# Row statistics split over two engines, later sums on GpSimd, and transfers spread out in a linear-attention and channel-mixing kernel

### What is the reference?

```python
# x: [8, 8192, 1024], per core [8192, 1024]; 16 heads of 64, F = 64
def attn(x):                       # x is the layernorm of the input
    q, k, v = heads(x @ Wq + bq), heads(x @ Wk + bk), heads(x @ Wv + bv)
    qp = relu(q @ rw) + 1e-6       # per head
    kp = relu(k @ rw) + 1e-6
    kv = einsum('bhsf,bhsd->bhfd', kp, v)
    norm = einsum('bhsf,bhf->bhs', qp, kp.sum(axis=2))
    return merge(einsum('bhsf,bhfd->bhsd', qp, kv) / (norm + 1e-6)) @ Wo + bo
def ffn(x):                        # x is the layernorm again; x_prev is x one row up
    xr, xk = mu_r * x + (1 - mu_r) * x_prev, mu_k * x + (1 - mu_k) * x_prev
    return sigmoid(xr @ W_r) * (square(relu(xk @ W_k)) @ W_v)
x = x + layernorm(attn(layernorm(x)))
x = x + layernorm(ffn(layernorm(x)))
```

### Which lines change?

Tiles 4 and 5 get their statistics on VectorE, between its first four and its next four K units; ScalarE keeps tiles 6 and 7, and writes their variance by one more small operation each. GpSimd's first sum waits until all 12 K units of the first step are clamped, and its request for the third `xt` tile comes ahead of the sums. From then on GpSimd asks for one `xt` tile in each step, where it asked for two in every second step. VectorE takes the statistics of tiles 16 to 19 in the second half of step 2 (places 4 to 7) instead of at places 0, 2, 4 and 6. The transfer of Wvf is requested after the four differences of the first block of h2 are formed, instead of when the last G unit is done, and so behind one `xt` tile and the scaling of the next block.

```diff
--- before.py
+++ after.py
@@ -26,7 +26,7 @@
     "wst4", "wst5", "wst6", "wst7", "wstB", "wstC", "wsum", "cen", "fold", "feA", "feD",
     "wal", "wrl", "wfl", "wvl", "bkx", "b1", "b1e", "b2", "b2e", "bos", "boc",
 
-    "xt0", "xt1", "xt2", "bst", "mvs", "xsm", "xss", "ngm", "lnA", "rs", "nmr", "rsw",
+    "xt0", "xt1", "xt2", "bst", "mvs", "xsm", "xss", "xvr", "ngm", "lnA", "rs", "nmr", "rsw",
     "pk", "kst", "kmx", "hm", "pG", "gac", "pkv", "kacc",
 
     "hi", "lo", "pS", "pC", "Sev", "kcol", "ksbd", "tmp", "kvz", "kvT",
@@ -672,10 +672,9 @@
                 if u >= NU:
                     return
                 v.wait_ge(*xload(u))
-                if 4 <= u < 12:
-                    v.wait_ge(sem["mvs"], min(u - 3, 4))
-                elif u >= 12:
-                    v.wait_ge(sem["mvs"], u - 7)
+                if u >= 4:
+                    v.wait_ge(sem["mvs"], u - 3 if u < 6 else min(u - 5, 6)
+                              if u < 10 else u - 5)
                 for h in range(2):
                     v.bn_stats(bst[:, u % 4, h, :],
                                xslot(u)[:, 512 * h:512 * h + 512]
@@ -685,7 +684,7 @@
 
                 if u >= NU:
                     return
-                v.wait_ge(sem["bst"], 2 * (u if u < 4 else u - 4) + 2)
+                v.wait_ge(sem["bst"], 2 * (u if u < 6 else u - 2) + 2)
                 v.bn_aggr(mv[:, u, :], bst[:, u % 4, :, :]
                           ).then_inc(sem["mvs"], 1)
 
@@ -693,8 +692,9 @@
 
                 if j >= NU // 4:
                     return
-                sl = slice(4 * j, 4 * j + 4)
-                v.wait_ge(sem["mvs"], 4 if j == 0 else 4 * j)
+                sl = slice(4 * j, 4 * j + 2 if j == 1 else 4 * j + 4)
+                v.wait_ge(sem["mvs"], 6 if j == 1 else 4 if j == 0
+                          else 4 * j + 2)
                 v.tensor_scalar(negm[:, sl], mv[:, sl, 0], -1.0, None, OP.mult
                                 ).then_inc(sem["ngm"], 1)
 
@@ -704,10 +704,9 @@
                     return
                 sl = slice(4 * j, 4 * j + 4)
                 v.wait_ge(sem["rs"], j + 1)
+                v.wait_ge(sem["ngm"], j + 1)
                 if j == 1:
-                    v.wait_ge(sem["xsm"], 4)
-                else:
-                    v.wait_ge(sem["ngm"], 1 if j == 0 else j)
+                    v.wait_ge(sem["xsm"], 2)
                 v.tensor_tensor(nmr[:, sl], negm[:, sl], rstd[:, sl], OP.mult
                                 ).then_inc(sem["nmr"], 1)
 
@@ -777,6 +776,10 @@
                 if t == 0:
                     x_nmr(0)
                 k_max(t)
+            for u in (4, 5):
+                x_stat(u)
+                x_mean(u)
+            x_neg(1)
             for t in range(4):
                 k_out(8 + t)
                 k_max(8 + t)
@@ -791,7 +794,9 @@
                         k_out(k_of(s, t))
                     if s == 1:
                         x_stat(8 + t)
-                    elif t % 2 == 0:
+                    elif s == 2 and t >= 4:
+                        x_stat(12 + t)
+                    elif s > 2 and t % 2 == 0:
                         x_stat(4 * (s + 2) + t // 2)
                     if s == 1 and t == 5:
                         x_nmr(2)
@@ -803,7 +808,9 @@
                         x_mean(8 + t)
                         if t == 3:
                             x_neg(2)
-                    elif t % 2 == 0:
+                    elif s == 2 and t >= 4:
+                        x_mean(12 + t)
+                    elif s > 2 and t % 2 == 0:
                         x_mean(4 * (s + 2) + t // 2)
                     g_out(8 * (s - 1) + t)
                     if t == 7:
@@ -1100,12 +1107,12 @@
                 if j >= NU // 4:
                     return
                 sl = slice(4 * j, 4 * j + 4)
+                sc.wait_ge(sem["mvs"], 6 if j == 1 else 4 if j == 0
+                           else 4 * j + 2)
                 if j == 1:
-                    sc.wait_ge(sem["xss"], 4)
-                else:
-                    sc.wait_ge(sem["mvs"], 4 if j == 0 else 4 * j)
+                    sc.wait_ge(sem["xvr"], 2)
                 sc.activation(rstd[:, sl], mv[:, sl, 1], AF.Ln,
-                              scale=1.0 / D if j == 1 else 1.0,
+                              scale=1.0,
                               bias=lneps[:, 0:1]
                               ).then_inc(sem["lnA"], 1)
                 sc.wait_ge(sem["lnA"], j + 1)
@@ -1116,16 +1123,19 @@
 
                 sc.wait_ge(*xload(u))
                 sc.wait_ge(sem["wsum"], 8)
-                if u > 4:
-                    sc.wait_ge(sem["xss"], u - 4)
+                if u > 6:
+                    sc.wait_ge(sem["xss"], u - 6)
                 sc.activation(junk[:, 1, :], xslot(u), AF.Copy,
                               scale=-1.0 / D, accum_out=negm[:, u:u + 1]
                               ).then_inc(sem["xsm"], 1)
-                sc.wait_ge(sem["xsm"], u - 3)
+                sc.wait_ge(sem["xsm"], u - 5)
                 sc.activation(junk[:, 1, :], xslot(u), AF.Square,
                               bias=negm[:, u:u + 1],
-                              accum_out=mv[:, u, 1:2]
+                              accum_out=ssx[:, u:u + 1]
                               ).then_inc(sem["xss"], 1)
+                sc.wait_ge(sem["xss"], u - 5)
+                sc.activation(mv[:, u, 1:2], ssx[:, u:u + 1], AF.Copy,
+                              scale=1.0 / D).then_inc(sem["xvr"], 1)
 
             def h_make(u):
 
@@ -1149,7 +1159,7 @@
             x_rstd(0)
             for u in range(4):
                 h_make(u)
-            for u in range(4, 8):
+            for u in (6, 7):
                 x_stat(u)
             x_rstd(1)
             for u in range(4, 8):
@@ -1405,18 +1415,17 @@
                 g.wait_ge(sem["pk"], 8 * i + (8 if i % 2 else 12))
                 xt_load(j % NT, XT[j % 3], "xt%d" % (j % 3))
 
+            g.wait_ge(sem["kmx"], 2)
+            xt_load(2, XT[2], "xt2")
+            g.wait_ge(sem["kmx"], 12)
             for k in (0, 1, 2, 3, 8, 9, 10, 11, 4, 5, 6, 7):
                 k_add(k)
-                if k == 1:
-                    xt_load(2, XT[2], "xt2")
             for s in range(1, NS):
                 for t in range(8):
                     if k_of(s, t) is not None:
                         k_add(k_of(s, t))
-                    if s % 2 == 1 and t == 4 and s + 2 < NT:
+                    if t == 4 and s + 2 <= NT:
                         xt_next(s + 2)
-                    if s % 2 == 1 and t == 7 and s + 3 <= NT:
-                        xt_next(s + 3)
                     if s == NS - 2 and t == 3:
                         g.wait_ge(sem["cen"], 24)
                         g.dma_start(boB[:, :], bo_h.partition_broadcast(128)
@@ -1439,15 +1448,16 @@
             for k in range(4):
                 g.wait_ge(sem["gac"], 8 * (NS - 1) + 2 * k + 2)
                 w_cast("wr", WR, "wrl", k)
-            g.wait_ge(sem["pG"], 8 * NS)
-            for k in range(4):
-                w_cast("wvf", WV, "wvl", k)
 
             g.wait_ge(sem["pq"], 8)
             xt_load(2, h1T, "xt1")
             g.wait_ge(sem["qn"], 8)
             for k in range(4):
                 h1_scale(1)(k)
+
+            g.wait_ge(sem["dd"], 4)
+            for k in range(4):
+                w_cast("wvf", WV, "wvl", k)
 
             for i in range(NT):
                 if i + 2 < NT:
```

### Where does the old version spend its time?

How to read it: one execution, slowest core, us unless ns; L and a number is a source line. 1 busy time by engine, 2 the same in 40 slices (tenths; PEclk the granted TensorE clock), 3 DMA queues, 4 the chain that set the end, 5 groups by cost and what they waited for, 6 DMA issues and landing times.

```text
span 1669.3 us, 25743 instructions; the slowest of 8 cores (1655.9 to 1669.3 us)
## 1 busy us (share of the span) xinstructions
PE 1607.6 (96%) x7676; PEld 745.2 (45%) x7676; DVE 1125.0 (67%) x1763; ACT 867.0 (52%) x1509; POOL 335.1 (20%) x286
## 2 busy tenths in 40 slices
PE   4879999999999899999999999999999999999996
PEld 2334444444444544444444444444444444444453
DVE  5856667777556756768577586765768567685783
ACT  3523122212105456657667576665757567575664
POOL 1423333333463022020210202012020220202000
PEclk9999999999999999999999999999999999999998
DMA  9785466654859324142432424234232442424212
GB/s 240 196 151 152 93 123 178 121 156 136 91 74 192 58 33 125 36 131 50 133 89 69 133 51 127 61 104 133 51 121 43 129 129 38 131 45 127 82 46 101
DMA packets 123384, 178.68 MB, mean 107 GB/s; under 512 B 81008, under 2 KB 81008, under 8 KB 123248
## 3 DMA queue, kind: packets, MB, share of 16 engines
q1 hardware_dynamic: 101280, 134.52, 26.1%
q0 software_dynamic: 13712, 42.47, 17.5%
q10 hardware_dynamic: 8256, 0.03, 0.4%
HBM read 168.58 MB, written 33.59 MB: 121 GB/s over the span
## 4 chain that ended last, share of the span: by engine, by line
PE 90%; DMA 3%; DVE 2%; issue 2%; ACT 2%; DVEq 0%; SPq 0%; ACTq 0%
PE PS L316 38%; PE PS L440 12%; PE PS L347 12%; PE PS L593 12%; PE PS L333 11%; PE PS L447 2%; DMA RX<-x 1%; PE PS L585 1%; DMA RST<-wkT 1%; DMA RT<-RKB 1%; DVE bst L680 1%; DVE RV L980 0%; ACT junk L1121 0%; ACT junk L1242 0%; PE PS L306 0%
## 5 line engine op out<-in xcount | busy, mean ns | idle before, releaser
L333 PE MATMUL PS<-RW,RT 128*128 128x512 bf16 x1024 | 243.0, 382 | 0.1
L316 PE MATMUL PS<-RST,RV 128*128 128x512 bf16 x1024 | 223.6, 379 | 1.6 <-DVE RV L980 1.6
L316 PE MATMUL PS<-RWC,RW 128*128 128x512 bf16 x1024 | 223.8, 379 | 0.7 <-DVE RYF L929 0.7
L898 DVE TENSOR_TENSOR RYF<-PS,boB 128x1024 f32<-128x1024 f32 x64 | 78.4, 1224 | 212.5 <-PE PS L316 210.8
L316 PE MATMUL PS<-RWO,RT 128*128 128x512 bf16 x1008 | 220.2, 379 | 0.0
L593 PE MATMUL PS<-RV,RST 128*128 128x512 bf16 x896 | 211.7, 379 | 0.0
L440 PE MATMUL PS<-RT,RWQ 128*128 128x512 bf16 x960 | 210.8, 379 | 0.9 <-DVE RV L749 0.9
L1374 POOL TENSOR_TENSOR RKA<-RKA,RYF 128x512 f32<-128x512 f32 x128 | 148.4, 1159 | 276.7 <-DVE RYF L734 275.1
L1389 POOL TENSOR_TENSOR RT<-RT,rB 128x1024 bf16<-128x1024 bf16 x60 | 126.5, 2132 | 336.2 <-DVE RYF L951 281.9
L316 PEld LDWEIGHTS PS<-RST,RV 128*128 128x128 bf16 x1024 | 100.1, 98 | 122.3 <-issue 2.0
L333 PEld LDWEIGHTS PS<-RW,RT 128*128 128x128 bf16 x1024 | 100.5, 99 | 121.3 <-issue 4.4
(11 more groups left out here) (132 smaller groups left out, 2048.4 us busy)
## 6 DMA issues: line engine op xcount, KB each, us to landing
RX<-x SPq DMA_DIRECT2D x128, 512.0 KB, 7.2
out<-RYF SPq DMA_DIRECT2D x64, 512.0 KB, 5.7
RT<-xt POOLq DMA_DIRECT2D x62, 512.0 KB, 8.0
RST<-wkT SPq DMA_DIRECT2D x8, 512.0 KB, 16.9
rB<-rsd SPq DMA_DIRECT2D x16, 256.0 KB, 3.1
boB<-wo SPq DMA_DIRECT2D x5, 512.0 KB, 3.5
boB<-wqT SPq DMA_DIRECT2D x4, 512.0 KB, 3.7
RWO<-wqT SPq DMA_DIRECT2D x4, 512.0 KB, 14.1
```

The source lines that it names most:

```text
L316: ins = pe.matmul(p[:, half * 512:(half + 1) * 512], lhs(kd), rhs(kd, half), start=(kd == 0), stop=(kd == NCH - 1))
L333: ins = pe.matmul(p, XT[j % 3][:, kd, i * 128:(i + 1) * 128], WP[:, kd, sl], start=(kd == 0), stop=(kd == NCH - 1))
L898: v.tensor_tensor(YF[:, s % 2, :], pair(s % 2), boB[:, :], OP.add).then_inc(sem["ye"], 1)
```

### What were the times without the change?

| what | value |
|---|---|
| time before, median of 3 | 1667.78 us (1667.71 to 1668.08) |
| profiled execution: its own time, span of its slowest core | 1670.83 us, 1669.3 us (core 3) |
| spans of the eight cores | 1655.9 to 1669.3 us |
| busy: TensorE, VectorE, ScalarE, GpSimd | 1607.6, 1125.0, 867.0, 335.1 us |
| chain of waits, TensorE's share | 90% |
| granted TensorE clock at 55 to 60, 60 to 65, 65 to 70 us | 1.00, 0.55, 0.76 |
| granted TensorE clock at 105 to 110, 110 to 115, 560 to 565 us | 0.83, 0.50, 0.50 |
| eight K matmuls in the chain at 68.38 us, at clock 1.00 soon after | 1.73 us |
| ScalarE's statistics of one tile in the chain (starts at 47.56, 50.14, 52.72 us) | 2.58 us each |
| VectorE's clamp of a K unit (line 734), at 40.35 us and at 41.41 us, as GpSimd adds | 0.29 us and 0.75 us |
| DMA busy share at 85 to 105 us; at 535 to 550 us; at 560 to 600 us | 0.94 to 1.14; 1.09 to 1.10; 0.03 |

### What was expected?

TensorE was taken to set the time nearly everywhere, so only its waits could pay: 6 + 9 + 6 = 21 us on this core, taken as 17 us, giving 1651 us, range 1643 to 1661.

### Did it help?

The kernel now needs 0.70% less time.

| | before | after |
|---|---|---|
| time, median | 1667.8 us | 1656.5 us (1655.15, 1656.47, 1658.05) |
| ratio, with its 95% interval | | 0.9930 (0.9916 to 0.9944) |
| profiled execution, span of its slowest core | 1669.3 us (core 3) | 1653.6 us (core 0) |
| spans of the eight cores | 1655.9 to 1669.3 us | 1644.9 to 1653.6 us |

Runs in which some cores show a lower granted clock than the others are left out of every median and ratio in this document, as the one at 1945.7 us after the change, with four cores at 0.83 to 0.84. The kernel is faster by about 11.5 us, or 0.7% (1667.8 against 1656.5 us); the two profiled executions lie further apart, by 15.7 us.

The account below looks back on a forecast made before the run.

Parts of the forecast that it names:

- reserve of 4 us: Sum of 21 us taken as 17 us, because other cores may have smaller waits and xt3 may come late for TensorE.
- First place: Start of the kernel: normalised tiles 4 us earlier, plus 2 to 3 us of half clock if the clock holds; 6 us.
- Second place: 80 to 112 us: one transposed tile a step and later statistics remove most stalls and half clock, 9 us of 11.
- strongest way to the other side: GpSimd's twelve sums delay the xt3 request; saved waits return there or as half clock, ending at 1672 us; slower 0.05.
- Third place: 543 to 560 us: without Wvf beside them, first h2 transposes take 5 to 6 us instead of 11.73; gain 6 us.

### Why the prediction held, and which step of it was mis-sized

The prediction gave 1651 us with a range of 1643 to 1661, from three places worth 6, 9 and 6 us on the slowest core, cut from 21 to 17 us for the other cores. The kernel took 1656.5 us: the direction and range held, and the gain was 11.5 us instead of 17. The term that was too large is the second, 9 us for the stretch behind 80 us, and with it the reserve of 4 us, too small for a new wait of 6.0 us and 2.7 us of half clock on the slowest core.

**The main cause.** The change takes several stalls of TensorE away and makes one. The gain is 5 to 6 us from the later transfer of the weight Wvf (moved alone, it took the kernel to 1662.2 us, 0.9966 of the time before, with an interval of 0.9952 to 0.9980) and, by subtraction, about as much from the first 150 us. What is missing is one new wait of TensorE for xt tile 3, the fourth of the transposed tiles of x. It is 3.5 to 6 us on seven of eight cores (in parts on core 7), followed on the slowest core by 2.7 us of half clock (3.57 and 2.62 us for eight matmuls that take 1.73 us each time). With the request for that tile moved ahead of GpSimd's held sums and nothing else touched, the kernel took 1648.2 us, 8.2 us less (about 7 by the ratios, 0.9889 against 0.9930). On the core without the wait in the changed kernel's own profile (core 6) the span was 1644.9 us, as on the slowest core with the request moved (1645.0).

**First place, waits at 55 us: right.** The prediction said that two tiles fewer for ScalarE and quicker clamps would bring the normalised tiles about 4 us earlier and keep the clock up. TensorE's wait for those tiles fell from 4.4 to 1.3 us, its 14th K unit (eight matmuls for one piece of kp) started 5.3 us earlier on the slowest core (61.9 to 56.6) and 4.6 us earlier on the median core, and the granted clock at 60 to 65 us was 1.00 where it had been 0.55. In the first step the clamps took 0.30 us on average with GpSimd silent and 0.57 us with its sums beside them, in two kernels that both ask for xt tile 3 early; the one with the sums held took 0.9889 of the time before, the one without 0.9919. The Trainium skill, "SBUF — State Buffer", section "SBUF: two separate sides", says that VectorE in a two-port mode and GpSimd take a shared pair of ports by an exclusive lock, so that the later one waits. The measured clamps agree with that, though no run shows in which mode a clamp works.

**Second place, 80 to 112 us: the cause of the old stalls was right, the size of the gain was not.** The prediction had one xt tile a step remove 9 of 11 us of stalls. The stalls for the late x tile did go (3.3 and 5.6 us of TensorE's waits are not in the profile after). But the stretch from the 14th K unit to the 25th G unit (the products of kp with the normalised tiles) only went from 89.4 to 84.2 us on the slowest cores, 5.2 us, where the 9 us and the 2 to 3 us of half clock counted with the first place would have made 11 to 12; on the median core it went from 84.3 to 82.6 us. With xt tile 3 asked for early the same stretch took 77.1 us on the slowest core, 12.3 us less than before, and 76.6 us on the median core. So what the prediction counted on the slowest core was there, behind the new wait.

The prediction named a wait for this tile as its strongest way to the other side, by GpSimd's twelve sums delaying the request until TensorE outruns it, and put only part of its 4 us of reserve against it. Measured, the request was not later than before (first request at 75.2 to 77.6 us before and 76.1 to 77.7 us after, over all cores). Two other times moved. The tile is needed some 11 us earlier once TensorE's stalls are gone: its first unit starts at 88.9 us with the request early, and at 99.6 us in the kernel before (median cores). And it landed later, at 90.1 to 96.0 us where it had been 83.3 to 89.7. With the old landing times the wait would have been at most about 1 us, so an estimate with the old length of the transfer would have shown that no margin was left, but not the size of the wait; that came with the longer transfer.

**Why the transfer was slower.** Before, the first of the two xt tiles went out 5.5 us ahead of four x tiles, whose loads are free to go when ScalarE has made the normalised tiles; after, with those made earlier, the x tiles went out 1 us ahead of it, and it took 18.01 us instead of 10.8. Between 79 and 91 us it had about two thirds of the DMA engines' time (65.5%). With the sums not held the request went out at 73.25 us, 5.5 us ahead of the x tiles again; it had 94.3% of the engines' time between 76 and 82 us, landed at 83.6 us, and TensorE did not wait for it. Holding the x tiles back instead gave nothing (1657.3 us): the wait moved to the x tiles on one core (12.0 us of VectorE) and stayed with `xt` on another (8.1 us), where the transfer took 20.2 us with the DMA engines to itself. Order alone does not explain every core either: on core 7 of the changed kernel the request went out 0.3 us ahead of the x tiles and took 17.6 us. So sharing with the x tiles lengthened the transfer where it was followed, and a second cause on some cores stays open. The Trainium skill, "DMA: Bandwidth & Descriptors", section "Queues, rings and completion order", says that each DMA engine goes in turn round the queues that have work for it, a packet at a time. The shares of 65.5% and 94.3% agree with that, though the runs do not show the turns themselves.

**Third place, 543 to 560 us: right.** The prediction gave 6 us for Wvf's transfer out of the way of the transposes of h2. Their time in the chain of waits went from 11.73 to 4.60 us, a little under the 5 to 6 expected, and the 6.1 us wait disappeared. From the first matmul of q to the first of r the slowest core took 71.2 us instead of 77.3; with Wvf put back in the changed kernel it was 75.3 to 78.9 us on the six cores that can be compared, and with Wvf alone moved in the kernel before 69.2 us on the median core instead of 75.4. The half clock of that place was said to be hidden by VectorE's chain, and the 6 us gained, not 8 or 9, agree.

### What carries over to other kernels?

When stalls ahead of a transfer's first use are removed, set the time at which the data are now needed against the time at which the request now goes out, and look at which other transfers now start beside it; a request that stands in the program order of an engine with its own work does not move with the consumer. Keep requests ahead of bulk work that only has to be done some time. Holding that work back can still be right for another reason, here quicker clamps, once the request is no longer behind it. And compare all cores: here three of eight had the largest of the stalls that the change took away.

### What was not expected of the hardware?

A request 3 us earlier (73.25 instead of 76.06 us, and so ahead of four x tiles instead of behind them) landed 11 us earlier on the same core number (83.6 instead of 94.6 us). With no x tile beside it, the same transfer took 9.4 us on one core and 20.2 us on another of the same execution. And the same transposes of h2 took from 4.60 us to 15.02 us in the chain, depending on whether one weight was being transferred beside them.
